# Pool's order of gathers and scatters inside an expert, and two PSUM slots for the second product

## The edit

In the loop over an expert's further tiles Pool now issues the gather of output rows first, then the scatter, then the gather of inputs; an expert's first tile keeps its order. The second product of tile n writes PSUM slot n % 2, the add reads that slot, and the semaphore `y_added` starts at 2 and not at 1, so that the second product of tile n waits for the add of tile n-2, where it waited for that of tile n-1. Pool's waits on `y_added` are raised by one to mean what they did. No buffer is added.

```diff
                 def gather_y(n, h, first):
                     if not (isinstance(n, int) and n == 0):
-                        pool.wait_ge(y_added, n + 1)
+                        pool.wait_ge(y_added, n + 2)
                     if first:
                         pool.wait_ge(put, n * 16)
...
                 def scatter_y(n, h):
                     pool.wait_ge(iz_made, n + 1)
-                    pool.wait_ge(y_added, n + 2)
+                    pool.wait_ge(y_added, n + 3)
...
                 def tile(n, first):
-                    scatter_y(n - 1, n * 4 + 1)
-                    gather_x(n + AHEAD, n * 4 + 2)
-                    gather_y(n, n * 4 + 3, first)
+                    if first:
+                        scatter_y(n - 1, n * 4 + 1)
+                        gather_x(n + AHEAD, n * 4 + 2)
+                        gather_y(n, n * 4 + 3, True)
+                    else:
+                        gather_y(n, n * 4 + 1, False)
+                        scatter_y(n - 1, n * 4 + 2)
+                        gather_x(n + AHEAD, n * 4 + 3)
                     aim(n, n * 4 + 4)
...
-                    dve.scalar_tensor_tensor(out=yo.rearrange("p (a c) -> p a c", a=2), in0=f2[:, 0, :, 0:384],
+                    dve.scalar_tensor_tensor(out=yo.rearrange("p (a c) -> p a c", a=2), in0=f2[:, bass.ds(n % 2, 1), :, 0:384].rearrange("p o a n -> p (o a) n"),
...
-                dve.sem_inc(y_added, 1)
+                dve.sem_inc(y_added, 2)
...
                 def second_product(n, s):
                     pe.wait_ge(hid_made, n + 2)
                     pe.wait_ge(y_added, n + 1)
+                    slot = bass.ds(n % 2, 1)
...
-                                last = pe.matmul(f2[:, 0, a, 0:384], h_part[:, m, :], w_part[:, s, m, a * 384:(a + 1) * 384],
+                                last = pe.matmul(f2[:, slot, a, 0:384].rearrange("p o n -> p (o n)"), h_part[:, m, :], w_part[:, s, m, a * 384:(a + 1) * 384],
```

## The program it belongs to

```python
scores = softmax(xf @ gate_weight.T).T               # 8 experts x 1250 rows
vals, idx = top_k(scores.reshape(-1), 2 * 1250)      # 2500 (expert, row) pairs
gate = zeros(8 * 1250).at[idx].add(vals).reshape(8, 1250)
h = gelu(einsum('sd,edh->esh', xf, w1) + b1)         # 768 -> 384
out = einsum('esh,ehd->esd', h, w2) + b2             # 384 -> 768
y = einsum('es,esd->sd', gate, out)                  # a row's experts are summed
```

## Baseline

| | before |
|---|---|
| median of three runs | 1865.01 us |
| the profiled execution's own time | 1864.28 us |
| its span in the trace | 1862.5 us |
| TensorE busy | 1399.1 us (75%) |
| VectorE busy | 1206.9 us (65%) |
| ScalarE busy | 617.0 us (33%) |
| Pool busy | 308.6 us (17%) |
| adds of a tile to its output rows (`yo`) | 24, mean 1018 ns |

### One profiled run, no edit

How to read it: one execution, slowest core, us unless ns; L and a number is a source line. 1 busy time by engine, 2 the same in 40 slices (tenths; PEclk the granted TensorE clock), 3 DMA queues, 4 the chain that set the end, 5 groups by cost and what they waited for, 6 DMA issues and landing times. The chain is left out here.

```text
span 1862.5 us, 25330 instructions
## 1 busy us (share of the span) xinstructions
PE 1399.1 (75%) x7380; PEld 1220.6 (66%) x7381; DVE 1206.9 (65%) x2268; ACT 617.0 (33%) x962; POOL 308.6 (17%) x379
## 2 busy tenths in 40 slices
PE   2778886519695967999999995799986146887774
PEld 1235661409494966999999994699983035777764
DVE  7897878357999957788788783422323885443431
ACT  2011110312020125888788784422202100332320
POOL 2011111025444000000000001200000401344443
PEclk9967995659897988999999997899996555988997
DMA  5000000743231347642212214721104302344431
GB/s 140 10 17 21 25 24 28 188 133 115 80 111 53 104 114 170 171 113 75 65 51 59 67 38 119 219 76 50 51 10 126 102 25 83 117 143 138 150 124 54
DMA packets 79844, 165.78 MB, mean 89 GB/s; under 512 B 15936, under 2 KB 44860, under 8 KB 78268
## 3 DMA queue, kind: packets, MB, share of 16 engines
q1 hardware_dynamic: 55112, 109.19, 20.3%
q10 hardware_dynamic: 18656, 32.59, 6.3%
q0 software_dynamic: 6000, 23.05, 3.8%
HBM read 121.25 MB, written 49.99 MB: 92 GB/s over the span
## 5 line engine op out<-in xcount | busy, mean ns | idle before, releaser
L1083 PE MATMUL at_acc<-at_h,at_q 125*125 (+1 forms) x2400 | 401.3, 330 | 53.5 <-DVE at_q L1031 30.4
L1083 PEld LDWEIGHTS at_acc<-at_h,at_q 125*125 125x125 f32 x2400 | 394.3, 189 | 60.5 <-issue 44.2
L800 DVE CUSTOM_DVE_ANT_0 pj_junk<-pj_as_bc,far 125x1250 bf16<-125x1250 f32 x120 | 220.3, 1898 | 19.9 <-DMA pj_as_bc<-as_dram 19.9
L1027 DVE TENSOR_TENSOR at_e<-at_e 125x1250 f32<-125x1250 f32 x120 | 174.7, 1456 | 76.7 <-ACT at_e L972 70.3
L1031 DVE SCALAR_TENSOR_TENSOR at_q<-at_e,at_cntt 125x1250 f32<-125x1250 f32 x120 | 175.4, 1462 | 13.3 <-PE at_acc L1083 0.8
L971 ACT ACTIVATE at_e<-at_d_bc,src_score 125x1250 f32<-125x1250 f32 x120 | 162.1, 1351 | 54.1 <-DVE at_q L1031 45.4
L339 PE MATMUL ps_c<-b1h,a1h 125*128 x476 | 139.7, 374 | 37.0 <-DVE b1h L489 25.9
L972 ACT ACTIVATE at_e<-at_d_bc,src_score 125x1250 f32<-125x1250 f32 x120 | 160.2, 1335 | 0.0
L339 PEld LDWEIGHTS ps_c<-b1h,a1h 125*128 x476 | 47.3, 103 | 127.0 <-issue 118.5
L489 DVE TENSOR_SCALAR b1h<-cols,col_t 125x313 f16 x476 | 116.9, 308 | 0.0
L1135 POOL TENSOR_TENSOR mx_w_lo<-mx_w,mx_w_hi 128x768 fp32r<-128x768 f32 x9 | 17.9, 1993 | 588.6 <-ACT mx_w_hi L1184 588.6
(11 more groups left out here) (293 smaller groups left out, 2501.4 us busy)
## 6 DMA issues: line engine op xcount, KB each, us to landing
ex_w<-in_w_dram SPq DMA_DIRECT2D x16, 1152.0 KB, 6.7
at_d_bc<-dd_dram SPq DMA_DIRECT2D x12, 1093.8 KB
h_dram<-pj_ht ACTq DMA_DIRECT2D x30, 337.8 KB
agg_dram<-at_agg SPq DMA_DIRECT2D x12, 840.0 KB
mx_a_in<-agg_dram ACTq DMA_DIRECT2D x30, 336.0 KB
pj_w<-in_W_dram SPq DMA_DIRECT2D x18, 384.0 KB, 4.9
mx_w<-in_W_out_dram SPq DMA_DIRECT2D x18, 384.0 KB, 3.8
at_h<-h_dram ACTq DMA_DIRECT2D x2, 3377.5 KB
```

Source lines behind the costliest of these rows:

```text
L800: dve.tensor_tensor_reduce(out=junk[:, j % 2, :], in0=as_bc[:, h % 2, :], in1=far[:, j, :], scale=1.0, scalar=-3e38, op0=ALU.add, op1=ALU.max,
L1027: dve.tensor_tensor(e[:, i % EB, 0, :], e[:, i % EB, 0, :], e[:, i % EB, 1, :], ALU.max).then_inc(greater, 1)
L1083: last = pe.matmul(acc[:, b, o * CH:(o + 1) * CH], q[:, i % QB, j * P:(j + 1) * P], hs, start=(i == 0 and o == 0), stop=(i == NT - 1), ski ...
```

## On the chip

The kernel now needs 1.5% less time.

The changed kernel takes 1836.82 us (median of four runs, 1831.85 to 1837.65) beside 1864.26 us before (median of four): a ratio of 0.9845 with a 95% interval of 0.9824 to 0.9866, a gain of 27.4 us. The profiled execution took 1837.55 us, with a span of 1835.6 us.

A forecast was written before the change was run, and what follows sets the result against it. Inside an expert, a ring through Pool and the DMA queue was taken to bound the kernel. Turns of 10.27 us would fall to 8.6 us; 16 x 1.7 = 27 us gained gives 1838 us, between 1822 and 1860 us.

The forecast's parts named there:

- The ring through Pool: Inside an expert, add, Pool's issues and the output rows' landing, which releases the next add, set a turn of 10.27 us.
- What ends the new turn is the scatter's landing: Inside an expert, the next add also waits for the index column, so for the scatter, landing 6.2 to 7.0 us after the add.
- The turn: 7.9 to 8.7 us by Pool: From add to add inside an expert: scatter's landing, 0.6 us for the index column, 1.03 us for the add; 8.6 us taken.
- Two terms: Inside an expert's turn: 0.8 us on Pool before the scatter's issue, and 0.6 us for the index column after its landing.
- The flight: The scatter inside an expert, issue to landing: 3.1 us in the median, up to 3.9 us if the gather ahead slows it.
- The chain from the gather of inputs: Inside an expert, over turn, second product, gelu and add: 17 to 19 us for two tiles, holding some turns at 9.
- TensorE drops out of the ring by the second slot: Inside an expert, the second product no longer starts when the add has ended, so TensorE leaves the ring; no separate gain given.
- Sixteen turns gain 27 us: About 16 of 24 tiles are not the first of their expert; each gains 1.7 us, 27 us together.
- The other side: Scatter between two gathers inside an expert takes 6.95 us; turn 11.7 us, kernel 1888 us; chance of slower 0.08.

## Looking back

### Why the prediction was right

Main cause: inside an expert, Pool's gather of inputs no longer stands between an add and the two transfers that release the next add. The turn, from the start of one add to the start of the next, fell from 10.28 to 8.34 us in the mean over 16 turns, 31.05 us in the pair of traces; the seven turns between experts, whose order was left as it was, sum to 93.89 and 93.90 us. What the gather of inputs cost there was Pool's time to issue it, some 2.1 us, and not a slower flight of what came behind it: the gather of output rows took 3.8 us from issue to landing in the median, before and after.

- *The ring through Pool sets the end, not TensorE.* Right, and shown by parts: Pool's new order with one PSUM slot ran at 0.9823 of the time before (0.9772 to 0.9873), and the two slots with the old order at 1.0018 (0.9994 to 1.0041). TensorE had waited 44.2 us for the add; with the slots alone that wait went, and came back as waits for the input rows (13.3 us before, 42.1 us with the slots) and their low halves (5.6 and 20.0 us). The wait was slack, not cost.
- *What ends the new turn is the scatter's landing, over the index column that the add waits for: Pool rewrites that column only when the scatter that reads it has landed.* Right for most turns: 11 of the 16 ended with the index column, ten of these by the scatter's landing and one because Pool was still issuing the gather of inputs; before, all had ended with the output rows. With the scatter put behind the gather of inputs, and the gather of output rows still first, all 16 ended there, and the kernel took 1871.76 us beside 1868.55: nothing was left of the gain. With the scatter first, the gather of output rows second and that of inputs last, it took 1842.69 us, a ratio of 0.9851. So what counts is that the gather of inputs comes behind both, not that the gather of output rows comes first.
- *The turn: 7.9 to 8.7 us by Pool, 8.6 us with some turns at 9 for the inputs' sake.* Right in kind. (The terms as given add up to 7.8 to 8.6 us.) Thirteen turns took 8.10 us in the mean and three, held by the gather of inputs, 9.29 to 9.43 us; all 16 give 8.34 us, 0.26 us less than was reckoned. Two terms were mis-sized, in opposite ways: Pool took 0.40 us to prepare the scatter right behind another issue, not 0.8, so that the scatter went out 2.71 us after the add and not 3.1; and from its landing to the add it took some 0.78 us, not 0.6 (the scatter issued at 1661.21 flew 3.56 us, and the add began at 1665.55). The flight of 3.5 us lay inside its 3.1 to 3.9. The chain from the gather of inputs was reckoned at 17 to 19 us for two tiles; the pairs of turns that end with the three long ones took 17.40, 17.41 and 17.88 us.
- *TensorE drops out of the ring by the second slot.* Not needed: with Pool's new order and one slot the turn was 8.31 us, beside 8.34 us with both changes. The prediction gave this part no time of its own, and no gain from it was measured.
- *Sixteen turns gain 27 us.* The loop gained 31.05 us in the pair of traces, 16 x 1.94 us. The stages up to the first add, whose code is the same, took 4.19 us longer in that execution of the changed kernel, so the spans differ by 26.9 us. The gain per turn was reckoned too small by about as much, so the closeness of 1838 us predicted to 1836.82 us measured is in part luck.
- *The other side: a scatter between two gathers takes 6.95 us, as at an expert's border.* It did not come. The scatter's flight was 3.5 us in the median, where it had been 3.1 us. The 6.95 us belonged to a passage at which a weight load was on its way too; see the last section.

### What to carry to other kernels

Where one engine issues several transfers in turn, write down for each of them what its landing releases: a transfer that looks three tiles ahead belongs behind all those that the next step of the ring waits for, and behind the last of them, not just the most visible one. Then look whether its own chain still has room: here the later gather of inputs held three turns of 16. An engine's large wait (44.2 us here) proves no cost; before giving the engine room, look at whether the step that it feeds waits for something else that lands later.

### What the runs showed of the hardware

Pool prepared the scatter faster behind another issue than after a wait: the idle time just ahead of the scatter's issue was 0.59 to 0.61 us in most tiles of the kernel before, where Pool had waited for the add, and 0.16 us in all 16 turns inside an expert of the changed kernel, where Pool came from another gather's issue. In Pool's waits, before and after:

```profile
POOL out_dram L1540 <- issue: 13.2, 23, 0.8
...
POOL out_dram L1540 <- issue: 5.7, 23, 0.6
```

What makes the difference was not tried.

Pool's record of a transfer is not the transfer: the scatter's row lasts 1.03 us, while its landing comes 3.5 us after its start in the median. The Trainium skill, "Perfetto Trace Analysis", section "DMA Instruction — SWDGE (GPSIMD)", says that such a row ends when the last descriptor is written and leaves out the movement of data. The trace agrees that the movement lies outside the row, by these 1.03 and 3.5 us; when the descriptors were written it doesn't show.

The last scatter, with no transfer of the loop beside it, took 2.94 us before and after. The Trainium skill, "DMA: Bandwidth & Descriptors", section "Anatomy of one DMA — SWDGE (gpsimd) path", gives about 2.0 us fixed and the bytes over 436 GB/s; for 128 rows of 768 floats (393,216 bytes) that is an estimate of 2.9 us, which agrees.

At five of the seven passages between experts the scatter took 6.2 to 7.0 us before and 6.2 to 7.2 us after. The loop holds ten weight loads of 1,152 KB on another queue, two for each of five experts, and in both traces the first load of each pair was issued 0.3 to 0.6 us after one of these five scatters. The load beside the scatter of 6.95 us (issued at 1728.72, before), and a pair from the trace after:

```profile
1729.33 0.38 SPq L1448 DMA_DIRECT2D ex_w<-in_w_dram  x1
...
1746.97 7.23 DMA out_dram<-ex_yo,ex_iz
...
1747.61 0.38 SPq L1448 DMA_DIRECT2D ex_w<-in_w_dram  x1
```

At the two passages without a load the scatter had landed within 4.4 us in both traces, for by then Pool wrote the index column of the next gather of output rows without a wait for it. The gathers around the scatter don't explain the long flight either: between two gathers inside an expert it took 3.4 to 3.8 us where the chain of waits of the changed kernel shows it, and at most 5.05 us where that of the run with the order alone does. So the long flights go with the weight loads; that the loads cause them is likely but not shown, as no run left them out.

The time up to the first add, in stages with the same code, lay between 1592.42 and 1600.67 us in the six traces. Nothing in these runs says why.
